# A decoder layer on eight cores: reordered last group, gathers issued singly, and row turns inside cross attention

### What does this kernel compute?

```
x = x + attn(layernorm(x))      # 32 query heads, 8 kv heads, head size 128, causal over 64 tokens,
                                # plus a second, latent attention with the same queries
x = x + xattn(layernorm(x), ctx)
#   qh = softmax(Wq q, over the 64 channels of a head) * scale; kh = softmax(Wk k, over tokens)
#   out = Wo (context^T qh) + bo;  out / norm(out) * g * sqrt(64)
x = x + ffn(layernorm(x))
#   weights: columns gathered by an index, rounded to int4 in blocks of 16, each with its own scale
#   activations: rounded to fp8 in blocks of 16, the last 128 columns twice
#   h = silu(A Wg^T) * (A Wu^T);  y = quant(h) Wd^T
```

### Which lines change?

The schedule string moves a turn or two between groups, and the last group has its weighted values earlier, with units between the parts of the output projection. Gathers of down rows and up rows, which were issued several in a row, are issued one at a time at named places; eight more ring slots, in buffers that are free by then, take the gathers of late rows. Of the late uses two to seven, which stood ahead of cross attention, one stays there; six (CROSS_BACKS) stand inside its loop with one unused matmul behind each; five fewer are left in the loop of the feed-forward's input stage. All eight cross tiles are shifted and summed on VectorE. ScalarE's table for Sqrt and for Exp is loaded ahead by an activation of a spare column. The first q weights come in two transfers, seven unused matmuls stand at the very start, and two of three passes of the second down product stand ahead of the third turn of the hidden values.

```diff
-SCHEDULE = "tttt tttdtd tbtbdtd tbtbtdt tbtdtt tbtdtdb dbddbdbbb"
+SCHEDULE = "tttt tttttd tbdttbd tbdttbt ttdttbd tbdtdbd bdddbbbb"
-TAIL = 2
-LATE = 8
+TAIL = 1
+LATE = 9
...
+FIRST_FILLS = {(1, 1): 2, (1, 2): 3, (2, 5): 4, (3, 1): 5, (3, 2): 6, (3, 5): 7}
+UP_GATHERS = {(1, 4): 0, (1, 5): 1, (2, 0): 2, (2, 1): 3}
+UP = 2 * FT
+LAST_FILLS = {1: [UP + 5], 2: [UP + 6], 3: [UP], 4: [UP + 7], 5: [UP + 1], 6: [UP + 2]}
+CROSS_FILLS = {1: UP - 2, 3: UP - 1}
...
-            for name, cols in (("first_q", slice(0, c)), ("first_kv", slice(c, c + 2 * HD)), ("first_lk", None),
+            for name, cols in (("first_q", slice(0, c // 2)), ("first_q2", slice(c // 2, c)), ("first_kv", slice(c, c + 2 * HD)), ("first_lk", None),
...
-            late(-2, 3)
+            late(-1, 2)
+            nc.scalar.activation(M.spare[:, 1:2], M.spare[:, 0:1], ACT.Sqrt)
             root(2)
-            late(3, LATE)
+            nc.scalar.activation(M.spare[:, 2:3], M.spare[:, 0:1], ACT.Exp)
+            late(2, 3)
...
+            pe.wait_ge(s["idle_rdy"], 1)
+            keep_busy(7, TB0_row)
             pe.wait_ge(s["const_ld"], 16)
...
             out_projection(g - 1, 0, range(2, GROUP))
-            out_projection(g - 1, 1, range(0, 2))
             uses(g, 1)
             turn_probabilities(g)
+            out_projection(g - 1, 1, range(0, 2))
+            weighted_values(g)
+            uses(g, 2)
             out_projection(g - 1, 1, range(2, GROUP))
-            uses(g, 2)
             uses(g, 3)
-            weighted_values(g)
+            out_projection(g, 0, range(0, 2))
             uses(g, 4)
+            out_projection(g, 0, range(2, GROUP))
             uses(g, 5)
-            out_projection(g, 0, range(0, 2))
+            out_projection(g, 1, [0])
             uses(g, 6)
-            out_projection(g, 0, range(2, GROUP))
-            late(-2, -1)
-            out_projection(g, 1, [0])
-            late(-1, 0)
             turn_columns(1)
             out_projection(g, 1, [1])
+            late(-1, 0)
+            out_projection(g, 1, [2])
+            spread_maxima(1)
             late(0, 1)
-            out_projection(g, 1, [2])
-            late(1, 2)
-            spread_maxima(1)
             out_projection(g, 1, [3])
+            late(1, 3)
...
-            for v in range(2, LATE):
-                late(v, v + 1)
-                keep_busy(1, TB0_row)
+            keep_busy(5, TB0_row)
...
-            pe.wait_ge(s["u_out"], backs_before(MID + LATE))
+            pe.wait_ge(s["u_out"], backs_before(MID + 3))
+            keep_busy(8, filler(MID + 2))
             for t in range(CROSS):
                 cross_turn(t)
                 if t + 4 < CROSS:
                     cross_project(t + 4)
-                keep_busy(3, UB0_row)
+                if t in CROSS_BACKS:
+                    v = 3 + CROSS_BACKS.index(t)
+                    late(v, v + 1)
+                    pe.wait_ge(s["u_out"], backs_before(MID + v))
+                    keep_busy(1, filler(MID + v))
+                else:
+                    keep_busy(2, filler(MID + 2 + len([x for x in CROSS_BACKS if x < t])))
...
             for h in (1, 0):
                 cols, _ = x_half(h)
                 project(M.PJ[h][:, cols], M.xT, M.onehot[:, :, cols], s["xp_full"])
-            for v in range(LATE + 2, NU_ROWS):
+                late(LATE + 6 - h, LATE + 7 - h)
+            for v in range(LATE + 7, NU_ROWS):
                 late(v, v + 1)
                 keep_busy(2, M.O[:, :])
...
             turn_hidden(1)
-            keep_busy(11, M.S[:, :])
+            down(1, range(2))
+            keep_busy(4, M.S[:, :])
             turn_hidden(2)
-            down(1)
+            down(1, range(2, 3))
             down(2).then_inc(s["yd_full"], 1)
...
+CROSS_BACKS = [0, 1, 2, 4, 5, 6]
...
 def on_act(t):
-    return t in (1, 3, 5)
+    return False
```

More of the change, by code:

```diff
@@ L152 @@
 RING = 8
-EXTRA = 3
 UNIT_SLOTS = 4
 HALF_SLOTS = 5
+EXTRA = FT
 def row_unit(r):
@@ L196, in ring_slot @@
     first = 2 * FT
-    return q % RING if q < first else RING + q - first if q < first + EXTRA else (q - EXTRA) % RING
+    return q % RING if q < first else RING + q - first
 def ring_before(q):
@@ L212, in ring_rows @@
     slot = ring_slot(q)
-    return mem.ring16[:, slot] if slot < RING else mem.halves[:, slot - RING]
+    return mem.ring16[:, slot] if slot < RING else mem.extra[slot - RING]
 def ring_freed(q):
@@ L244, in fills @@
     at = [[] for _ in USES]
-    left = list(range(RING, len(RING_ITEMS)))
+    left = list(range(RING, 2 * FT - 3))
     for v in range(MID):
@@ L248, in fills @@
             at[v].append(left.pop(0))
-    assert len(left) >= FT
-    return at, left
-FILLS, FILLS_LATE = fills()
+    assert not left
+    return at
+FILLS = fills()
+FIRST_FILLS = {(1, 1): 2, (1, 2): 3, (2, 5): 4, (3, 1): 5, (3, 2): 6, (3, 5): 7}
[3 more added lines that the diff above has]
+CROSS_FILLS = {1: UP - 2, 3: UP - 1}
 def backs_before(v):
@@ L267, in last_down_back, with freed_extra, extra_half @@
     return max(back_number(u) for u in range(len(UNITS)) if UNITS[u][0] == "down")
+def freed_extra(i):
+    if i < HALF_SLOTS:
+        return "back", back_number(max(u for u in range(len(UNITS)) if u % HALF_SLOTS == extra_half(i)))
+    return (("S_full", KVH), ("S_full", KVH), ("AV_full", KVH), *[("o_done", 2 * KVH)] * 3)[i - HALF_SLOTS]
+def extra_half(i):
+    return (len(UNITS) + i) % HALF_SLOTS
 def rope_columns(r):
@@ L340, in __init__ @@
         self.top, self.flag = few(2), few(1, I32)[0:1, :]
-        self.spare = few(1)
+        self.spare = few(4)
         self.gsc = few(10)
@@ L363, in __init__, with pair @@
         self.vals = sb("vals", [P, 2, (1 + GROUP) * HD])
+        def pair(room):
+            return room.bitcast(F16).rearrange("p (a n) -> p a n", a=2)
         self.s_sb = sb("s_sb", [P, HK, SEQ])
@@ L382, in __init__ @@
         self.halves = sb("halves", [P, HALF_SLOTS, 2, DM], F16)
+        a = self.aT[:, :, :, :].rearrange("p g a n -> p (g a n)")
+        self.extra = [self.halves[:, extra_half(i)] for i in range(HALF_SLOTS)] + \
+            [pair(self.qT[:, :, :].rearrange("p a n -> p (a n)")), pair(self.keys[:, 0:GROUP, :].rearrange("p a n -> p (a n)")),
+             pair(self.pT[:, :, :].rearrange("p a n -> p (a n)"))] + [pair(a[:, i * DM:(i + 1) * DM]) for i in range(3)]
         self.eT = [self.unit[:, 0:KT, :], d[:, 2:2 + KT, :]]
@@ L436 @@
 SEMAPHORES = (
-    "const_ld x_ld ctx_ld lq_ld cw_ld cq_ld ri_ld idx_ld first_q first_kv first_lk first_lv w_ld0 w_ld1 wo_ld0 wo_ld1 wo_ld2 "
+    "const_ld x_ld ctx_ld lq_ld cw_ld cq_ld ri_ld idx_ld first_q first_q2 first_kv first_lk first_lv w_ld0 w_ld1 wo_ld0 wo_ld1 wo_ld2 "
     "dve_own pool_own var_rdy root_rdy xn_rdy xT_full xT_rdy lq_full lq_rdy "
@@ L444 @@
     "ring_ld0 ring_ld1 ring_ld2 ring_ld3 ring_ld4 ring_ld5 ring_ld6 ring_ld7 ring_ld8 ring_ld9 ring_ld10 "
+    "ring_ld11 ring_ld12 ring_ld13 ring_ld14 ring_ld15 ring_ld16 ring_ld17 ring_ld18 "
     "idle_rdy bits16 x3_rdy onehot_rdy cq_full qs_rd cq_exp cq_rec cq_norm cq_norm_last cqT_full cqT_rdy y_full sq_rdy ss_full nrm_rdy inv_rdy inv_full red_in red_row red_most red_out "
@@ L555, in gather @@
                                                in_offset=bass.IndirectOffsetOnAxis(ap=idx, axis=0))
+            nc.gpsimd.memset(M.idle[:, :], 0.0).then_inc(s["idle_rdy"], 1)
             if sweep is not None:
@@ L570, in _ @@
             nc.gpsimd.memset(M.spare[:, :], 0.0)
-            nc.gpsimd.memset(M.idle[:, :], 0.0).then_inc(s["idle_rdy"], 1)
             pool.wait_ge(s["const_ld"], 16)
@@ L575, in _, with gather_rows @@
             nc.gpsimd.tensor_copy(M.identh[:, :], ident).then_inc(s["bits16"], 1)
-            def gather_rows(m):
-                for k in range(KT):
+            def gather_rows(m, ks=range(KT)):
+                for k in ks:
                     gather(M.wraw[:, m, k, :], D["w_gu"][m], M.idx_in[:, k:k + 1]).then_inc(wg_ld[m], 16)
@@ L609, in fill_ring @@
                 if slot >= RING:
-                    pool.wait_ge(s["back"], last_down_back())
+                    freed, count = freed_extra(slot - RING)
+                    pool.wait_ge(s[freed], count)
                 elif ring_before(q) is not None:
@@ L637, in uses @@
                     at_use(v)
+                if (g, place) in FIRST_FILLS:
+                    fill_ring(FIRST_FILLS[g, place])
+                if (g, place) in UP_GATHERS:
+                    gather_rows(1, [UP_GATHERS[g, place]])
+                if g == KVH - 1 and place in LAST_FILLS:
+                    for q in LAST_FILLS[place]:
+                        fill_ring(q)
             for r in range(3):
@@ L644, in _ @@
                 add_rope(1, r)
-            gather_rows(1)
             add_rope(2, 0)
             pool.wait_ge(s["eT_full"], KT)
-            for q in range(0, KT):
-                fill_ring(q)
+            fill_ring(0)
             add_rope(2, 1)
```

(71 more changed lines are left out.)

### Where does the old version spend its time?

The page is one execution under the profiler, slowest core; times in us unless marked ns, Lnnn a source line. Parts: engine busy times, 40 slices in busy tenths (PEclk is TensorE's granted clock), DMA queues, the critical chain, the costliest instruction groups (busy, mean ns, idle before and its releaser), DMA issues. The chain is left out here.

```text
span 334.3 us, 5509 instructions; the slowest of 8 cores (323.9 to 334.3 us)
## 1 busy us (share of the span) xinstructions
PE 299.6 (90%) x2079; PEld 191.7 (57%) x2079; DVE 204.4 (61%) x427; ACT 152.3 (46%) x288; POOL 160.9 (48%) x165
## 2 busy tenths in 40 slices
PE   1799999979969899999998999969759999999973
PEld 0766758645755675775774774544423466654431
DVE  2066657519699577877777677551446424937882
ACT  1106252214546537538457257465786553781110
POOL 3033361563657645866747447676527483211310
PEclk9999999979989999999999999996995699999999
DMA  7999999999964982995995450742523202100001
GB/s 167 317 333 283 310 331 334 314 333 320 334 228 141 298 314 91 319 333 156 271 358 192 157 186 36 217 185 63 160 86 69 75 17 63 25 2 1 0 2 40
DMA packets 14802, 62.36 MB, mean 187 GB/s; under 512 B 1872, under 2 KB 3040, under 8 KB 11824
## 3 DMA queue, kind: packets, MB, share of 16 engines
q1 hardware_dynamic: 7888, 42.19, 39.0%
q0 software_dynamic: 3776, 14.11, 14.0%
q10 hardware_dynamic: 3104, 5.64, 4.4%
HBM read 56.03 MB, written 5.90 MB: 185 GB/s over the span
## 5 line engine op out<-in xcount | busy, mean ns | idle before, releaser
L1406 PE MATMUL O<-wo,aT 128*128 128x512 f32 x128 | 64.8, 631 | 1.8 <-ACT aT L720 1.8
L604 POOL TENSOR_TENSOR halves<-unit,halves 128x512 f16<-128x512 f32 (+2 forms) x34 | 38.4, 1128 | 14.6 <-ACT halves L720 14.5
L596 POOL TENSOR_TENSOR unit<-unit,w_scale 128x512 f32<-128x512 f32 (+1 forms) x22 | 23.3, 1058 | 39.0 <-ACT unit L756 38.9
L754 ACT ACTIVATE unit<-unit 128x512 f32<-128x512 f32 (+2 forms) x34 | 20.8, 610 | 44.2 <-DVE unit L964 42.7
L1406 PEld LDWEIGHTS O<-wo,aT 128*128 128x128 f32 x128 | 23.3, 202 | 19.9 <-issue 17.8
L1359 PE MATMUL PJ<-xT,qkv_room 128*128 128x128 f32 x256 | 33.3, 288 | 0.9 <-DMA qkv_room<-w_qkv 0.9
L1359 PEld LDWEIGHTS PJ<-xT,qkv_room 128*128 128x128 f32 x256 | 31.5, 202 | 2.8 <-issue 1.6
L720 ACT ACTIVATE halves<-unit 128x512 f16<-128x512 f32 (+2 forms) x34 | 20.9, 614 | 26.3 <-POOL unit L596 26.3
L1396 PE MATMUL PJ<-qkv_room,xT 128*128 128x512 f32 x64 | 31.1, 619 | 0.0
L961 DVE TENSOR_REDUCE u_rec<-UB 128x32 f32<-128x512 f32 (+2 forms) x34 | 22.6, 666 | 7.9 <-PE UB L1303 5.5
L939 DVE TENSOR_TENSOR rope<-PJ,const 64x512 f32<-64x512 f32 (+1 forms) x48 | 26.7, 555 | 0.7
(11 more groups left out here) (238 smaller groups left out, 574.5 us busy)
## 6 DMA issues: line engine op xcount, KB each, us to landing
qkv_room<-w_qkv SPq DMA_DIRECT2D x7, 2560.0 KB
wo<-w_o SPq DMA_DIRECT2D x16, 1024.0 KB, 14.9
scratch<-halves ACTq DMA_DIRECT2D x20, 256.0 KB, 6.2
qkv_room<-w_qkv SPq DMA_DIRECT2D x2, 1024.0 KB, 12.7
wlk<-w_lk SPq DMA_DIRECT2D x8, 256.0 KB, 11.3
qkv_room<-w_qkv SPq DMA_DIRECT2D x1, 512.0 KB, 11.1
scratch<-halves ACTq DMA_DIRECT2D x2, 192.0 KB
ring<-scratch,bits POOLq DMA_INDIRECT x19, 3.4
```

The source lines that it names most:

```text
L596: nc.gpsimd.tensor_tensor(unit, unit, spread(scale_of(M, u), w // BLK), ALU.mult)\
L604: nc.gpsimd.tensor_tensor(lo, unit_of(M, u)[0:n, 0:w], hi, ALU.subtract).then_inc(s["quant"], 1)
L754: nc.scalar.activation(unit, unit, ACT.Copy, scale=WS, bias=ROUND).then_inc(s["raised"], 1)
L1406: ins = T.matmul(M.O[:, :], M.aT[:, g % 2, kind * GROUP + h, :], M.wo[:, q % WO_SLOTS, h, :], start=(q + h == 0), stop=(q == 2 * KVH - 1 a ...
```

### How fast was the old version?

| | |
|---|---|
| time, median of 3 runs | 334.25 us (332.66 to 334.56) |
| profiled execution, its own time | 336.13 us |
| span of the slowest core in it (core 7) | 334.3 us, mean granted clock 0.958 |
| span of the fastest core in it (core 0) | 323.9 us, mean granted clock 0.976 |
| busy share, slowest core: TensorE, VectorE, ScalarE, GpSimd | 90%, 61%, 46%, 48% |
| TensorE idle for the first q weights (DMA), slowest core | 0.9 us |
| TensorE idle in the window 60 to 100 us, two longest waits | 2.5 and 1.9 us |

### Did it help?

The kernel now needs 2.4% more time.

The changed kernel took 343.26 us in the median (341.16 to 350.14), against 334.4 us for the kernel before; the ratio is 1.0235, with a 95% interval of 1.015 to 1.032. The forecast was 320.8 us. Every run of the changed kernel in this measurement had one to three pairs of neighbouring cores at a mean granted clock of 0.86 to 0.91, while the profiled run of the kernel before had no core under 0.958, and its runs in the ratio took 332.66 to 334.56 us, like that one. Those are the three times given above for the kernel before; a fourth run of it took 369.7 us, with its clocks not recorded.

A forecast was written before the change was run, and what follows sets the result against it. The prediction took TensorE, 90% busy, to set the end, so gains come from filling its waits or removing its work where other engines have finished; terms of about 13.5 us off 334.25 us gave 320.8 us, range 315 to 328.

The forecast's parts named there:

- short dips: Tile loop of cross attention: the clock fell to 0.59 after an idle 3.79 us in the kernel before.
- The strongest way to the other side: Tile loop: three engines near 2.2 us a tile, six turns cost more there than ahead, 337 us; slower given chance 0.04.
- first cross projection: Ahead of cross attention: it can start at once when tokens are written, no longer behind six row turns; 3 us.
- first group's scores: Start of the kernel: first q weights split into two transfers give 0.9 us at most.
- last group's scores: Groups before the last: single gathers save perhaps 1.5 of the 4.4 us of waits between 60 and 100 us.
- end of the output projection: Last group: earlier weighted values hide the 1.80 us wait and some slow clock, one unit fewer stands there; 3 us.
- squares summed, behind the tile loop: Tile loop: VectorE sums three more tiles, cadence about 2.2 us a tile; 1 us gained on cores at full clock.
- second pair of input transposes: Feed-forward's input stage: with six turns fewer TensorE meets VectorE, which is done at 295.11; 2 us.
- last down matmul ends: Tail: eight of the twenty matmuls go ahead of the last turn, less a short wait; 1.4 us.
- the clock in the loop of the slowest core: Tile loop: eight unused matmuls shorten the idle before the clock's fall; maybe 4 us, counted as 1 us.
- the single gathers: Between 60 and 100 us: issuing gathers singly saves perhaps 1.5 of the 4.4 us of waits.

### Why was the prediction wrong?

**What set the measured time.** The forecast was a gain of 13.5 us, to 320.8 us, and the kernel was measured at 343.26 us. The main cause is a state of the clock that the same program meets in some executions and not in others: a pair of neighbouring cores, or several pairs, run for about 160 us at a granted TensorE clock of 0.81. In the profiled execution that was cores 2 and 3 from 134 to 294 us and cores 4 and 5 from 118 to 279 us, and the slowest core took 339.6 us where core 7 of the same execution, at full clock, took 315.8 us. Such a stretch at 0.81 is called an episode here. Run again on another chip, the same kernel met no episode in six runs and took 324.12 us, against 332.78 us for the kernel before beside it: ratio 0.9778, interval 0.9722 to 0.9834. On a third chip it met one in all six runs and took 341.33 us, and there the kernel before met one in nine of eleven and took 348.91 us. Times without an episode were 323.3 to 327.9 us changed and 329.2 to 334.9 us before; with one, mostly 340 to 345 us and 346 to 352 us. The change makes the kernel about 2.2% faster at like clocks (8.7 us, where 13.5 us were forecast); 1.0235 compares unlike clocks.

**The step that failed** is the one that took 334.25 us as the level from which to subtract, with TensorE at full clock but for short dips. An episode, 16.9 us in the core that has it, was put at nothing. The kernel before was known only from runs without one, and the forecast's range, 315 to 328 us, held no case in which TensorE is slowed for half the kernel. The strongest way to the other side that it named (the six row turns lengthen the tile loop and the clock falls on every core, 337 us) isn't what set the 343.26 us: the episodes begin more than 100 us ahead of the loop. Without an episode the loop, from the first cross projection to the squares' sum, took 24.4 to 25.4 us in six of eight cores, against 25.3 to 30.9 us before. In the two others the clock did fall, and it took 30.4 and 32.8 us.

**What was shown, and what not.** That an episode costs 17 us is shown within one execution: cores 2 and 3 at 331.8 and 331.3 us beside cores 0 and 1 at 314.3 and 315.0 us, same program. That no part of the change is needed for one is shown too: the kernel before had them, the changed kernel with its whole start put back had one in two of five runs (336.1 and 336.6 us), and without the seven unused matmuls in one of five. What starts an episode is not shown. Whether the changed kernel draws episodes more easily than the one before stays open. On the third chip the kernel before had a pair under 0.93 in 16 of 44 cases (11 runs of four pairs each), the changed one had it in 14 of 24, and its variant with three gathers later in 21 of 32. Pairs of one run needn't be independent, so this is a hint that the changed program draws them more often, not proof; and on the second chip it was none in 24 against two in 44. In the first measurement the changed kernel had it in all six runs, the kernel before in its profiled run not, and the record doesn't say whether they shared a chip.

**The terms of the sum, at full clock.** The traces allow this with the fastest core of each kernel, which had no episode and few dips: core 0 of the kernel before (323.9 us) and core 3 of the changed kernel on the second chip (313.6 us). Points of TensorE's timeline, in us:

| | before | changed | gained in this stretch | forecast |
|---|---|---|---|---|
| first group's scores | 27.4 | 25.3 | 2.0 | 0.9 |
| last group's scores | 205.9 | 206.6 | -2.7 | 1.5 |
| end of the output projection | 233.9 | 230.2 | 4.3 | 3 |
| first cross projection | 240.5 | 234.3 | 2.5 | 3 |
| squares summed, behind the tile loop | 265.9 | 258.7 | 0.9 | 1 |
| second pair of input transposes | 286.95 | 277.95 | 1.9 | 2 |
| last down matmul ends | 318.6 | 308.8 | 0.9 | 1.4 |

The gains add up to 9.8 us. The forecast's terms in the table add up to 12.8 us, and with 1 us more for the clock in the loop of the slowest core to 13.8 us; the forecast wrote 13.5. The other cores differ from these two, as said below. These are the lines of the kernel before behind the table:

```profile
205.91 0.38 PE L1452 MATMUL S<-mask,ident 128*128 128x512 bf16 x1 [0.55 <-POOL keys L589]
...
232.78 1.13 PE L1406 MATMUL O<-wo,aT 128*128 128x512 f32 x2
...
240.50 1.13 PE L1596 MATMUL PJ<-wlk,qkv_room 64*128 64x512 f32 x4
```

and those of the changed kernel at full clock, second chip:

```profile
206.58 0.38 PE L1491 MATMUL S<-mask,ident 128*128 128x512 bf16 x1
...
229.17 1.08 PE L1445 MATMUL O<-wo,aT 128*128 128x512 f32 x2
...
234.29 1.13 PE L1636 MATMUL PJ<-wlk,qkv_room 64*128 64x512 f32 x4 [2.06 <-DVE qkv_room L948]
```

- The middle groups are the term with the wrong sign. The forecast gave the single gathers 1.5 us of the waits between 60 and 100 us, and put down nothing for the middle groups beyond that. Those waits did shrink, from 4.5 to 3.3 us, and by the fourth group's scores the changed kernel was 4.1 us ahead (103.98 against 108.09 us). Then it gave this back. Up to the fifth group's scores it lost 3.1 us: TensorE waits 1.9 us there for VectorE's block scales and 1.0 us for GpSimd's halves, and in this core of the kernel before it waits for nothing. From the sixth group's scores to the seventh's it lost 1.7 us: seven units stand there instead of six, with waits of 1.7 and 0.6 us.
- What the middle pays, the last group gets back with interest. The output projection no longer waits 1.8 us for the heads' outputs, as the forecast said. But with the order of the middle as before and all the rest changed, TensorE waited 2.9 us for GpSimd's halves in the same group instead; the group took 27.4 to 30.3 us over the eight cores, as in the kernel before (26.7 to 29.2), and the kernel took 329.4 us. In the changed order it takes 23.7 us in all eight cores of the second chip. So the two terms belong together; the forecast had booked one of them. With start and middle both put back, the rest of the change took 331.5 us against 332.8 us, a gain of 1.3 us, where the forecast had booked 11.4 us for it.
- The start gained 2.0 us between these two cores, not 0.9: the first q projection begins at 9.82 us instead of 11.95 us. But the cores differ: over all eight it begins at 10.3 to 13.3 us before (11.65 in the mean) and at 9.8 to 10.9 us changed (10.42), which is 1.2 us. With the weights in one transfer the mean was 11.35 us, in one execution each. The kernel took 325.0 us then against 324.1, which the intervals don't separate.
- First cross projection, tile loop, input stage: 2.5, 0.9 and 1.9 us on this core, as forecast within half a microsecond. With all tiles summed on VectorE, it takes 2.1 us a tile and TensorE, with a row turn, 2.3 us (its turns begin at 242.48, 244.74 and 247.00 us), so VectorE doesn't hold it up. In the input stage's loop six row turns fewer are left, not five as the description of the change has it.
- The tail gave 0.9 us instead of 1.4: a wait of 0.69 us for the hidden values' copy stands where the unused matmuls were, and one of 0.42 us comes new ahead of the last transposes. In three of the eight cores (2, 4 and 5) it lost 0.8 us: fewer unused matmuls stand there, the clock falls (to a mean of 0.57 from 312 to 316 us on core 4), and the stretch takes 32.4 to 32.5 us, where all cores of the kernel before take 31.7.

**Why even the undisturbed 324.1 us lies above 320.8.** The time is that of the slowest core, and there more is lost than in the table. Besides the middle groups, one die pays a new wait. On cores 5 to 7 of the second chip TensorE starts the cross projections not 2.1 but 5.6 to 5.8 us after its unused matmuls:

```profile
PE PJ L1636 <- issue: 5.8, 1, 5.8
```

From the end of the output projection to the first cross projection these cores need 7.7 us; core 3 needs 4.1 us and the kernel before 6.6 us. There the forecast's 3 us are lost again. In the first profile of the changed kernel, the one with the episodes, cores 0 to 3 have this wait. ScalarE stands idle 3 to 6 us ahead of its second row copy, and the root that TensorE's operands need stands behind that copy. Eight gathers go out back to back on GpSimd at that time; with three of them moved into the tile loop ScalarE's wait fell from 3.9 to 5.4 us to 2.5 to 2.7 us, and the kernel's time stayed within 1 us, with an episode in every run of both. What ScalarE waits for is not shown. Its timeline on core 3 of the first profile after:

```profile
244.80 1.02 ACT L746 ACTIVATE w_room<-UB 128x1024 f16<-128x1024 f16 x1 [1.24 <-issue]
249.75 1.02 ACT L746 ACTIVATE w_room<-UB 128x1024 f16<-128x1024 f16 x1 [3.93 <-remote]
250.79 1.28 ACT L884 ACT_TABLE_LOAD   x1
```

TensorE idles meanwhile, so the clock falls to 0.50 there (0.55 in the mean of 250 to 258 us) and the first four matmuls of the projections take 2.08 us, not 1.13. In the first measurement this came on top of the episode. The 23.7 us between cores 3 and 7, from the same points as in the table, are 14.9 us up to the end of the output projection (1.2 of them from the start), 3.4 us for this wait, and 2.0, 1.8 and 1.7 us in the stretches behind it.

The slowest core of the profiled execution without an episode (core 4, 326.2 us, in a run of 327.87 us) is held up elsewhere. Behind the eight unused matmuls TensorE still stands idle for 4.45 us ahead of the first turn of the tile loop, its clock then stays at 0.5 for some 13 us, and the loop takes 32.8 us:

```profile
243.70 0.81 PE L1313 MATMUL TB<-const,qkv_room 128*128 128x128 f32 x4 [4.45 <-POOL qkv_room L711]
```

and the window behind it:

```profile
246.00:256.00 10.00, 10.00 (x40) 5.50 (x40) 6.04 (x12) 4.06 (x6) 4.06 (x4) 0.50 0.11 36
```

(In the window: TensorE busy for all of 10 us, granted clock 0.50.) The forecast had counted 1 us for these unused matmuls. On most cores more came of it, though these matmuls weren't tested alone: of 16 cores of the changed kernel without an episode, from three executions, two had a loop of over 26.0 us, against five of eight in the kernel before.

### What carries over to other kernels?

Before a comparison of two eight-core kernels is believed, look at the mean granted clock of every core in every run: if one kernel's runs all have pairs of cores near 0.90 and the other's have none, the ratio says nothing of the change, and the same pair of kernels has to be run side by side again, on another chip too. Spans of the cores at full clock inside the same execution tell at once what the program itself takes. And when units of side work are moved out of a late stage, look in the stage that gets them for the engine that will now end last; here the one paid 2.7 us and the other gained 4.3. Take such terms from all cores, and from the slowest above all: the fastest core's table showed nothing of the loop of 32.8 us that set the time of its execution.

### What did the runs show of the hardware?

- A third level of TensorE's clock, 0.81, beside 0.5 and 1.00. It comes to two neighbouring cores at once (0 and 1, 2 and 3, 4 and 5, or 6 and 7) and lasts about 160 us in each of the four executions traced with it, whenever it began: 134 to 294 us and 118 to 279 us in the first profile after, 101 to 259 us in the kernel without the seven unused matmuls, 33 to 193 us in two cores of the kernel with three gathers later. Windows of one of these (length in us; busy us and instructions of TensorE, its weight loads, VectorE, ScalarE and GpSimd; granted clock, DMA share, GB/s):

```profile
20.00:32.00 12.00, 9.81 (x82) 5.95 (x81) 5.56 (x12) 5.44 (x10) 3.27 (x3) 1.00 1.00 332
34.00:190.00 156.00, 155.89 (x997) 107.07 (x996) 112.08 (x198) 65.86 (x113) 81.94 (x79) 0.81 0.80 255
192.00:194.00 2.00, 2.00 (x15) 1.05 (x15) 1.90 (x4) 0.83 (x2) 1.98 (x3) 0.91 0.80 213
194.00:300.00 106.00, 96.04 (x745) 60.02 (x744) 66.93 (x147) 67.31 (x107) 62.13 (x61) 1.00 0.36 109
```

  The Trainium skill, on its page "TensorE: Matmul & The Clock Gate", section "Seeing it yourself", describes a peak-current limiter that takes a whole die to 13/16 of the clock and holds it there while the load lasts. The level agrees, 13/16 being 0.8125. The extent doesn't: cores 0 and 1 stood at 0.989 and 0.984 while cores 2 and 3 of their die had it. Nor does the duration: in the windows above it ended after 160 us with TensorE busy for 2.00 of 2.00 us. Here the measurement decides.
- How often the level came differed between the chips: in one of eleven runs of the kernel before on the second, in nine of eleven on the third. Each chip was measured once, so chip and time aren't told apart. A pair can have the level for most of a run: with cores 2 and 3 at a mean of 0.82 (no trace was taken; two episodes would give this) the variant with three gathers later took 353.5 to 354.2 us, against 338.7 to 341.2 us in its other runs.
- A wait of ScalarE of 2.4 to 6.3 us whose releaser the profile doesn't name comes in some or all cores of one die at a time, ahead of a row copy at the same place, in every profiled execution with the changed last group, and in none of the kernel before.
